# Another queue for the modulation weights, the ternary sum on VectorE, W_q b_k as a last column, and new orders

### What is the reference?

```python
mod = (silu(c) @ wmod).reshape(2, 6, 1, 256)
sa, ca, ga, sb, cb, gb = (mod[:, 0], mod[:, 1], mod[:, 2], mod[:, 3], mod[:, 4], mod[:, 5])
ga = (2 * (ga >= 0) - 1) * maximum(abs(ga), 0.25)      # gb alike
h = layernorm(x) * (1 + ca) + sa
q, k, v = split(h @ w_qkv.T + b_qkv, 3)
x = x + ga * ((softmax(q @ k.T / 16) @ v) @ w_out.T + b_out)
h = layernorm(x) * (1 + cb) + sb

def ternary_quant(w):                                  # groups of 64
    w = w.astype(bfloat16)
    scale = clip(mean(abs(w_g)), 1e-8)
    w_hat = clip(round(w_g / scale), -1, 1) * scale
    return w + (w_hat - w)                             # in bfloat16
gate, up = split(h @ ternary_quant(w_gate_up).T, 2)    # 2048 x 256
hid = silu(gate) * up
x = x + gb * (rms_norm(hid) @ ternary_quant(w_proj).T) # 256 x 1024
```

### What was edited?

Five things change.

1. The first 512 KB of `wmod` (columns 0 to 512) are issued from ScalarE's queue, behind the three small row loads. On the sync engine's queue the order of loads is new: the gate part of `wmod` comes right behind the first batch's x, then half of the second x, `wout`, and the query and key weights in two transfers.
2. The ternary sum w + (w_hat - w) is made on VectorE as a seventh step of `quantise`; TensorE transposes one bf16 operand in place of two.
3. b_k is copied into an extra column of the key weights, so that the product A has W_q b_k as its last column (257 columns in place of 256); VectorE copies it out. The four products with b_k are gone from `vectors`.
4. b_q . b_k is formed from two per-partition products on VectorE and one matmul against ones, in place of two matmuls against a broadcast b_q.
5. The lists of all five engines and the banks are in a new order. Among them: `woT` goes behind `modGT`; both A products stand together; scores of batch 0 go ahead of `modB`; the warming matmuls are 8 before and 6 after `columns` (5 and 5 before).

```diff
-RATIO_STEPS = 6
+RATIO_STEPS = 7
...
-        bqr = sb("bqr", [P, 2, P])
+        bqk = sb("bqk", [P, 2])
+        wqbk = sb("wqbk", [P, DC])
...
-        wqkv = sb("wqkv", [P, 3, 2, D], scope=attention)
+        wqkv = sb("wqkv", [P, 3, 2, D + 2], scope=attention)
...
+            def load_query_key():
+                for m in (1, 0):
+                    sp.dma_start(wqkv[:, m, :, 0:D], wqkv_v[:, m, :, :]).then_inc(d_wqk, 16)
...
-            load_x(0)
-            sp.dma_start(wmod[:, :, 0:2 * D], wmod_v[:, :, 0:2 * D]).then_inc(d_modA, 16)
-            sp.dma_start(wqkv_s[:, 0:2, :], wqkv_v[:, 0:2, :]).then_inc(d_wqk, 16)
-            sp.dma_start(wout[:, :, :], wout_d.rearrange("(o p) d -> p o d", p=P)).then_inc(d_wout, 16)
-            sp.dma_start(wqkv_s[:, 2, :], wqkv_v[:, 2, :]).then_inc(d_wv, 16)
-            sp.dma_start(wmod[:, :, 2 * D:3 * D], wmod_v[:, :, 2 * D:3 * D]).then_inc(d_modG, 16)
-            load_x(1)
-            load_w(0)
-            load_w(1)
-            sp.dma_start(wmod[:, :, 3 * D:6 * D], wmod_v[:, :, 3 * D:6 * D]).then_inc(d_modB, 16)
-            for k in range(2, NCH):
-                load_w(k)
...
+            load_x(0, 0)
+            load_x(0, 1)
+            load_modulation(1)
+            load_x(1, 0)
+            load_out()
+            load_query_key()
+            load_x(1, 1)
+            load_w(0)
+            load_value()
+            load_w(1)
+            load_w(2)
+            load_w(3)
+            load_w(4)
+            load_modulation(2)
+            load_w(5)
...
@@ ScalarE @@
+            def load_modulation(part):
+                act.dma_start(wmod[:, :, 0:2 * D], wmod_d.rearrange("(p k) n -> p k n", p=P)[:, :, 0:2 * D])\
+                   .then_inc(d_modA, 16)
...
+            load_rows()
+            load_modulation(0)
             exp_c()
...
@@ VectorE @@
-                dve.tensor_copy(bqr[:, :, :], cols[:, 0, :, 2:3].to_broadcast([P, 2, P])).then_inc(s_bqr, 1)
+                dve.tensor_copy(wqkv[:, 1, :, D:D + 1], cols[:, 0, :, 3:4]).then_inc(s_bk, 1)
+                link(dve.tensor_tensor(bqk[:, 0:1], cols[:, 0, 0, 2:3], cols[:, 0, 0, 3:4], ALU.mult))
+                dve.scalar_tensor_tensor(bqk[:, 1:2], cols[:, 0, 1, 2:3], cols[:, 0, 1, 3:4], bqk[:, 0:1],
+                                         ALU.mult, ALU.add).then_inc(s_bqr, 1)
...
+                dve.tensor_copy(wqbk[:, dc:dc + 1], ps[:, D:D + 1]).then_inc(s_A, 1)
...
+                elif step == 6:
+                    ins = dve.tensor_tensor(diff[:, k % NDIFF, :], diff[:, k % NDIFF, :], wq[:, c, :], ALU.subtract)
                 else:
-                    ins = dve.tensor_tensor(diff[:, k % NDIFF, :], diff[:, k % NDIFF, :], wq[:, c, :], ALU.subtract)
+                    ins = dve.tensor_tensor(diff[:, k % NDIFF, :], diff[:, k % NDIFF, :], wq[:, c, :], ALU.add)
...
@@ TensorE @@
-                    ins = pe.matmul(ps[:, 0:D], wqkv[:, 0, j, dc * P:(dc + 1) * P],
-                                    wqkv[:, 1, j, :], start=(j == 0), stop=(j == 1))
+                    ins = pe.matmul(ps[:, 0:D + 1], wqkv[:, 0, j, dc * P:(dc + 1) * P],
+                                    wqkv[:, 1, j, 0:D + 1], start=(j == 0), stop=(j == 1))
...
-                for dc in range(DC):
-                    for j in range(2):
-                        pe.matmul(ps[:, dc:dc + 1], wqkv[:, 0, j, dc * P:(dc + 1) * P],
-                                  cols[:, 0, j, 3:4], start=(j == 0), stop=(j == 1))
-                for j in range(2):
-                    pe.matmul(ps[:, DC:DC + 1], bqr[:, j, :], cols[:, 0, j, 3:4], start=(j == 0), stop=(j == 1))
+                pe.matmul(ps[:, DC:DC + 1], ones[:, :], bqk[:, 1:2], start=True, stop=True)
...
-                    pe.matmul(dst, wq[:, c, cols_t], identb[:, :], start=True, stop=False)
-                    ins = pe.matmul(dst, diff[:, k % NDIFF, cols_t], identb[:, :], start=False, stop=True)
+                    ins = pe.matmul(dst, diff[:, k % NDIFF, cols_t], identb[:, :], start=True, stop=True)
```

More of the change, by code:

```diff
@@ L313, in _, with load_x, load_value, load_out @@
             out_v = out_d.rearrange("b (p i) d -> b p (i d)", p=P)
[L315 to L319, removed]
+            def load_x(b, half):
+                i = TB // 2 * half
+                sp.dma_start(x[:, b * TB + i:b * TB + i + 2, :].rearrange("p i d -> p (i d)"),
+                             x_v[b, :, i * D:(i + 2) * D]).then_inc(d_x[2 * b + half], 16)
+            def load_modulation(part):
+                a, z_ = ((0, 2), (2, 3), (3, 6))[part]
+                sp.dma_start(wmod[:, :, a * D:z_ * D], wmod_v[:, :, a * D:z_ * D])                  .then_inc((d_modA, d_modG, d_modB)[part], 16)
+            def load_query_key():
+                for m in (1, 0):
+                    sp.dma_start(wqkv[:, m, :, 0:D], wqkv_v[:, m, :, :]).then_inc(d_wqk, 16)
+            def load_value():
+                sp.dma_start(wqkv[:, 2, :, 0:D], wqkv_v[:, 2, :, :]).then_inc(d_wv, 16)
+            def load_out():
+                sp.dma_start(wout[:, :, :], wout_d.rearrange("(o p) d -> p o d", p=P)).then_inc(d_wout, 16)
             def load_w(k):
@@ L354, in _ @@
                              x[:, n:n + 2, :].rearrange("p i d -> p (i d)")).then_inc(d_out, 16)
+            load_x(0, 0)
[13 more added lines that the diff above has]
+            load_w(5)
+            spread_bias()
+            spread_gate()
+            store(0)
+            store(2)
+            store(4)
+            store(6)
             sp.wait_ge(d_out, 16 * NT // 2)
@@ L470, in _, with load_rows, load_modulation @@
         def _(act):
-            act.dma_start(rows[0:2, :], c_d).then_inc(d_rows, 16)
-            act.dma_start(rows[2:5, :], bqkv_d.rearrange("(r d) -> r d", r=3)).then_inc(d_rows, 16)
-            act.dma_start(rows[5:6, :], bout_d.rearrange("(r d) -> r d", r=1)).then_inc(d_rows, 16)
+            def load_rows():
+                act.dma_start(rows[0:2, :], c_d).then_inc(d_rows, 16)
+                act.dma_start(rows[2:5, :], bqkv_d.rearrange("(r d) -> r d", r=3)).then_inc(d_rows, 16)
+                act.dma_start(rows[5:6, :], bout_d.rearrange("(r d) -> r d", r=1)).then_inc(d_rows, 16)
+            def load_modulation(part):
+                act.dma_start(wmod[:, :, 0:2 * D], wmod_d.rearrange("(p k) n -> p k n", p=P)[:, :, 0:2 * D])\
+                   .then_inc(d_modA, 16)
             def exp_c():
@@ L631, in _ @@
-            t_hi(1, 1)
+            exponentials(3)
+            prob_t(2)
+            magnitudes(4, 0)
             v_hi(5)
-            exponentials(3)
-            spread_scales(2)
+            exponentials(4)
+            prob_t(3)
             v_hi(6)
[L636 to L642, removed]
             magnitudes(4, 1)
             prob_t(4)
+            v_hi(7)
@@ L658, in _ @@
             input_hi(2, 1)
+            w_t(1, 0)
+            w_t(1, 1)
+            w_t(2, 0)
+            prob_t(7)
+            silu(0)
             w_t(2, 1)
-            cast(5)
+            silu(1)
             w_t(3, 0)
[L662 to L665, removed]
             square(0)
+            silu(2)
             product_hi(0)
             square(1)
-            silu(2)
+            w_t(3, 1)
+            product_hi(1)
             silu(3)
-            product_hi(1)
-            spread_scales(5)
             silu(4)
             square(2)
+            spread_scales(4)
+            silu(5)
+            square(3)
+            product_hi(2)
             input_chunk("z2T", 1, 0)
-            square(3)
-            silu(5)
-            product_hi(2)
+            square(4)
             input_chunk("z2T", 1, 1)
-            square(4)
+            product_hi(3)
             silu(6)
             square(5)
-            product_hi(3)
+            silu(7)
             product_hi(4)
-            silu(7)
+            silu(8)
             square(6)
@@ L688, in _ @@
             product_hi(6)
-            silu(8)
+            silu(9)
             square(7)
-            silu(9)
+            square(8)
+            silu(10)
             product_hi(7)
-            square(8)
-            w_t(4, 0)
[L695 to L699, removed]
+            silu(11)
+            square(9)
+            product_hi(8)
+            spread_scales(5)
+            silu(12)
+            square(10)
+            product_hi(9)
+            product_hi(10)
+            w_t(4, 0)
+            silu(13)
             w_t(4, 1)
-            square(10)
-            silu(12)
-            silu(13)
+            silu(14)
+            w_t(5, 0)
+            w_t(5, 1)
+            silu(15)
             square(11)
-            product_hi(10)
-            w_t(5, 0)
             product_hi(11)
-            silu(14)
-            w_t(5, 1)
             square(12)
@@ L1007, in _ @@
             vectors()
+            quantise(0, 0)
+            quantise(1, SUMS)
+            key_bias()
+            quantise(0, 1)
+            bias_row()
             quantise(0, 2)
-            quantise(1, SUMS)
```

(229 more changed lines are left out.)

209 lines of the change are left out of this document (85 added, 124 removed), and 29 rows, old and new, of the table _ORDER.

### Where does the old version spend its time?

The page is one execution under the profiler, slowest core; times in us unless marked ns, Lnnn a source line. Parts: engine busy times, 40 slices in busy tenths (PEclk is TensorE's granted clock), DMA queues, the critical chain, the costliest instruction groups (busy, mean ns, idle before and its releaser), DMA issues.

```text
span 123.6 us, 2357 instructions
## 1 busy us (share of the span) xinstructions
PE 113.8 (92%) x766; PEld 98.8 (80%) x766; DVE 97.3 (79%) x246; ACT 77.7 (63%) x192; POOL 53.7 (43%) x73
## 2 busy tenths in 40 slices
PE   6597999999999969999999999994999999999980
PEld 6465998878898968989999777882778779999980
DVE  0553899969999589999997999999988648367532
ACT  3001478695999729897779989792799399400000
POOL 5330355051622095955419235873443448662000
PEclk9999999999999999999999999999999999999998
DMA  3899997000010200000000000000000000022222
GB/s 126 246 364 407 406 411 219 37 0 0 1 8 0 85 0 0 5 0 0 5 0 5 0 0 0 0 3 0 0 0 5 1 0 0 3 87 85 88 85 85
DMA packets 4888, 8.55 MB, mean 69 GB/s; under 512 B 1414, under 2 KB 1932, under 8 KB 4876
## 3 DMA queue, kind: packets, MB, share of 16 engines
q1 hardware_dynamic: 4864, 8.39, 19.0%
q10 hardware_dynamic: 12, 0.01, 0.1%
HBM read 7.35 MB, written 1.05 MB: 68 GB/s over the span
## 4 chain that ended last, share of the span: by engine, by line
PE 58%; issue 12%; DVE 12%; DMA 5%; ACT 4%; SPq 3%; POOL 3%; DVEq 0%; POOLq 0%
PE bank L1318 14%; PE bank L1377 13%; PE bank L1397 12%; DMA wmod<-in_L_wmod 5%; DVE bank L953 3%; PE bank L1270 2%; PE bank L1212 2%; PE bank L1224 2%; PE bank L1364 2%; PE bank L1240 1%; ACT hhi L497 1%; PE bank L1365 1%; PE bank L1344 1%; PE bank L1288 1%; PE bank L1386 1%
## 5 line engine op out<-in xcount | busy, mean ns | idle before, releaser
L1377 PE MATMUL bank<-hhi,wguT 128*128 128x512 f32 x64 | 26.1, 408 | 2.0 <-DVE hlo L814 1.8
L414 POOL TENSOR_TENSOR acc<-acc,sq 128x512 f32<-128x512 f32 x14 | 19.1, 1362 | 15.1 <-ACT sq L589 14.8
L1377 PE MATMUL bank<-hlo,wguT 128*128 128x512 f32 x64 | 25.2, 394 | 0.0
L1377 PEld LDWEIGHTS bank<-hhi,wguT 128*128 128x128 f32 x64 | 12.0, 188 | 5.5 <-issue 2.2
L1397 PE MATMUL bank<-wprT,ghi 128*128 128x256 f32 x64 | 15.5, 284 | 0.0
L1397 PE MATMUL bank<-wprT,glo 128*128 128x256 f32 x64 | 15.5, 283 | 0.0
L1377 PEld LDWEIGHTS bank<-hlo,wguT 128*128 128x128 f32 x64 | 12.0, 188 | 2.4
L953 DVE TENSOR_TENSOR bank<-bank,sg 128x512 f32<-128x512 f32 x16 | 10.8, 689 | 3.1 <-PE bank L1377 2.5
L959 DVE TENSOR_TENSOR glo<-bank,ghi 128x512 fp32r<-128x512 f32 x16 | 10.6, 682 | 3.1 <-ACT ghi L595 3.1
L408 POOL TENSOR_TENSOR hlo<-h,hhi 128x512 fp32r<-128x512 f32 x6 | 7.7, 1287 | 11.6 <-ACT hhi L497 9.2
L589 ACT ACTIVATE sq<-bank 128x512 f32<-128x512 f32 x14 | 8.7, 625 | 6.0 <-DVE bank L953 6.0
(11 more groups left out here) (139 smaller groups left out, 304.5 us busy)
## 6 DMA issues: line engine op xcount, KB each, us to landing
raw<-in_L_ffn_w_gate_up SPq DMA_DIRECT2D x4, 512.0 KB, 8.8
x<-in_L_attn_hidden_states SPq DMA_DIRECT2D x4, 256.0 KB, 5.3
raw<-in_L_ffn_w_proj SPq DMA_DIRECT2D x2, 512.0 KB, 4.7
out<-x SPq DMA_DIRECT2D x4, 256.0 KB, 2.0
wmod<-in_L_wmod SPq DMA_DIRECT2D x1, 768.0 KB, 9.3
wmod<-in_L_wmod SPq DMA_DIRECT2D x1, 512.0 KB, 6.1
wqkv<-in_L_attn_w_qkv SPq DMA_DIRECT2D x1, 512.0 KB, 6.8
wout<-in_L_attn_w_out SPq DMA_DIRECT2D x1, 256.0 KB, 6.9
```

The costliest lines, as they stand in the source:

```text
L414: pool.tensor_tensor(acc[:, b, :], acc[:, b, :], sq[:, u % NSQ, :], ALU.add).then_inc(s_acc, 1)
L1377: ins = pe.matmul(ps[:, :], wguT[:, c + (0 if name == "gate" else PR_CHUNKS), dc, t, :], half[:, dc, b, :], start=(dc == 0 and h == 0), st ...
```

### How fast was the old version?

| | |
|---|---|
| time, median of 3 (lowest, highest) | 124.72 us (123.16, 127.75) |
| profiled execution, its time | 125.4 us |
| its span | 123.6 us |
| granted TensorE clock, mean | 0.996 |
| DMA | 8.55 MB, mean 69 GB/s |

### What did the forecast say?

The prediction took TensorE as the limit, with VectorE just behind. From 124.7 us it took 4.7 us off TensorE and added 1.5 us of returning waits: 121.5 us, with a range of 118.5 to 125.0.

### What happened to the run time?

The edit saved 3.1% of the run time.

The changed kernel took 120.53 us (median of 4 runs, 119.64 to 122.25) against 124.99 us for the kernel before; the ratio is 0.969, with a 95% interval of 0.962 to 0.976. It leaves out executions that took markedly longer than the fastest of the same kernel, so it isn't quite the quotient of the medians. The profiled execution took 119.64 us, with a span of 117.8 us against 123.6 us, so of the 5.8 us between the two traces 1.3 lie outside the 4.5 us that the medians show. On another chip, beside other experiments, the same change gave 0.976 (0.970 to 0.983) and a span of 118.8 us.

The account below looks back on a forecast made before the run.

Parts of the forecast that it names:

- TensorE is the limit, VectorE just behind: From the modulation weights' arrival TensorE runs nearly without a gap; VectorE is busy 17.46 of 17.50 us in the attention's second half.
- Half of the transposes go, 2.7 us: In the weight transposes on TensorE, 48 of 96 bf16 matmuls, 0.056 us apart, go: 2.7 us saved.
- The added VectorE work is 5.2 us, of which 1.5 return as waits of TensorE: Six 128x1024 bf16 additions at 867 ns, four ahead of or around the first gate product; 1.5 of 5.2 us return.
- The products with b_k save 1.0 us, the loads 1.0 us: One small product replaces the last b_k product (1.26 us together), saving about 1.0; earlier wmod loads save 1.0 in the head.
- The rival, that VectorE sets the order and the kernel goes to 127.9 us: From scores to first products VectorE sets the order: 124.7 + 5.2 - 2.0 = 127.9 us; slower by over 2% had 0.10.

### Why was the prediction right in its time, and where its steps missed?

The prediction was 121.5 us with a range of 118.5 to 125.0; the kernel took 120.5 us. The direction and the size held; two terms were mis-sized, two were missing, and one rival turned out half true of the same parts in the old orders.

The main cause: the new orders let the other parts gain. The earlier head, the products with b_k and the ternary sum on VectorE together took 1.0045 times as long as the kernel before in the old orders, and 0.969 and 0.976 times in the new ones. The orders alone gave 1.003, the sum alone 1.029, and the parts without the sum in the old orders 0.990. The sum changes its sign with the orders. From the first product of `values` to the end, the trace of before took 98.6 us, with the new orders 97.0, and with orders and sum 94.6. These 4.0 us (0.36 of them for transposes that moved ahead of that product) are most of the 4.8 and 5.8 us by which the two traces of the change are shorter; the rest, 0.8 to 1.8 us, lies in the head, the work ahead of that product.

- *TensorE is the limit, VectorE just behind.* That held in the main. In the changed kernel TensorE is busy for the whole of the 37.09 us between the first values product and the first gate product. But behind the first gate product TensorE waits for VectorE to make `hlo` (the lower half of the gate products' input) and `glo` (the lower half of the hidden layer): 2.0 us before the change and 1.3 us after.
- *Half of the transposes go, 2.7 us.* The sum of w and w_hat - w on VectorE took 2.4 us off the stretch behind the head in the new orders, 97.0 to 94.6, and TensorE's busy time there fell by as much.
- *The added VectorE work is 5.2 us, of which 1.5 return as waits of TensorE.* This step failed twice. The mean of 867 ns of the subtraction, from which the 5.2 were taken, held one instruction of 1.76 us that ran beside GpSimd, and five of 0.65 to 0.72; an addition took 682 ns, 4.1 us for six. And in the new orders none of it came back: TensorE waited for 0.9 us for `hlo` and 0.4 us for `glo` with the sum, and for 0.9 and 0.5 us without it. In the old orders more came back than TensorE saved. The stretch behind the head was 3.8 us longer with the sum than without it; 1.4 of these are a longer wait for the first residual, which hung there on the output bias's row (it came through DRAM in 14.5 us in place of 12.6, on another chip), and 2.4 us are left for the sum. The ratios, 1.0045 and 0.990, say 1.8 us. The mechanism, as read from the traces, is where a step stands in VectorE's list, and beside what it runs. With the sum right in front of `hlo`, TensorE's wait for `hlo` was 2.5 us in place of 1.8; with the chunk's last steps behind `hlo` it was 0.9 us, with the sum or without. And with the sum ahead of it, a later VectorE step fell beside GpSimd's work and took 2.31 us in place of 1.22, behind which TensorE waited for 1.7 us for the lower half of the probabilities. No run moved one such step by itself.
- *The products with b_k save 1.0 us, the loads 1.0 us.* The small products with b_k in front of the output bias's went from 1.26 us to 0.14, by the starts in the timelines. But in the head of the changed kernel TensorE waits 1.0 us for `uk`, a small vector from VectorE, which it did not in the kernel before or with the new orders alone, so the net worth of the b_k column isn't known. The loads were worth 0.4 to 1.3 us in the traces (1.25 on one chip), and with the old loads the change was no slower by the times (0.966). And the two were not the whole head: the warming products, which the prediction left out, account for 1.4 us of it. With 5 and 5 of them in place of 8 and 6, and nothing else changed, the first values product started 1.4 us later, as the small products behind them took 1.1 us in place of 0.65. Against this the new order alone put the first values product 1.2 us later, 0.36 us for the transposes that moved ahead of it; it also asks early for a weight that the old loads bring late, and TensorE stood idle for 2.1 us.
- *New orders* had no term of their own. Behind the head they are worth 1.3 us of waits, and they decide the sign of the sum. One of these waits, 1.0 us for the first residual, hung in the kernel before on the bias row's way through DRAM; the new orders send the row 7 to 9 us sooner, and the wait is gone.
- *The rival, that VectorE sets the order and the kernel goes to 127.9 us,* is half of what the old lists do: with all parts in them the kernel took 1.0045 times the time of before, 125.6 us on 125.0, so what the head gained was eaten, but the net loss of 3.2 us that the rival summed up wasn't reached. With the ternary sum alone it was 1.029 times, 128.6 us, a part of which may be a lower granted clock (0.97 to 0.98 against 0.98 to 1.00). The busy shares, on which the forecast rests, don't tell the old lists from the new.

That the total came within 1.0 us of the measured one is in part luck. The forecast took off 3.2 us net, and 4.5 were measured; it priced the parts without asking in which order they stand, and in the old orders the same parts gain nothing.

What stays open: the times don't resolve what single parts are worth in the new orders. The change without the sum timed at 0.969 (0.955 to 0.983), that with the old loads at 0.966 (0.961 to 0.970), that with the old warming products at 0.981 (0.962 to 1.000), and the change at 0.969 and 0.976. The split of the gain rests on the traces, one for each variant and not all from one chip; they agree with one another within 0.3 us behind the head wherever orders and sum are alike. How the b_k column and the loads share what the warming products leave of the head wasn't tried, nor was any single move of the new lists.

### What carries over to other kernels?

Where two engines are both nearly full, a trade of work between them has no price of its own: look up, on the engine that receives it, which result the other engine waits for next, and try the new work behind that one. Test an order with the change that needs it, as either alone can show nothing or a loss. When a wait is taken to be the cost of new work, look at what released it: here 1.4 us of one was a slower transfer. And compare traces from a mark that all variants reach, here the first values product; stretches behind it repeated within 0.3 us, at a granted clock of 0.99 or more there, where the total times scattered by 2 us.

### What did the runs show of the hardware?

More warming products ahead of the real ones paid here, even where they seem to fill a wait only: with 8 and 6 in place of 5 and 5 the first values product came 1.4 us sooner, in traces from two chips. In the kernel before, with 5 of them, 1.3 us of idle time and 5 more, four fp32 transposes at 9.86 us took 1.13 us; with 8 and 6 and no such gap they took 0.64 us. The column of the granted clock shows 1.00 in both. That the slow ones ran at the lower level is inferred from a third trace, where the same transposes took 1.02 us in a stretch that has a granted clock of 0.50 (1.2 of 2.4 GHz), behind 2.1 us in which TensorE did nothing and 1.3 us of work. The Trainium skill, "TensorE: Matmul & The Clock Gate", Part 1, says that "the default state is throttled, and activity releases the throttle"; the durations here agree.

One bf16 subtraction of 128x1024 on VectorE took 1.77 us where it ran beside GpSimd's additions to `acc`, and 0.69 us for the addition of the same shape right behind it. The Trainium skill, "SBUF — State Buffer", section "Who interferes with whom", has a VectorE instruction with two inputs in SBUF contend with a GpSimd instruction that reads SBUF; both did here. The other five subtractions of the kernel before took 0.65 to 0.72 us. A mean over all six, 867 ns, is then no price for a seventh.

A 2 KB row sent to DRAM and spread from there to 128 partitions took 12.9 us in the trace of before, 8.1 us to land and 4.8 us for the way back. It took 12.4 us after the change and 14.5 us in the trace with all parts in the old orders, on another chip.
